# Self-attention steps in another order on TensorE, VectorE and ScalarE, and the rotation sums on VectorE

### What does this kernel compute?

```python
# l0a: self-attention with rotated queries and keys
q, k, v = split_heads(layernorm(x) @ in_proj_w.T)
q, k = rot(q), rot(k)     # ya = xa*cos - xb*sin ; yb = xa*sin + xb*cos
p = softmax(where(causal, q @ k.T * 0.25, min))
x = x + merge_heads(p @ v) @ out_proj_w.T
# l0f: the same without rotation, ahead of router and experts
n = layernorm(x)
q, k, v = split_heads(n @ w_qkv)
h = layernorm(n + merge_heads(softmax(masked(q @ k.T * 0.25)) @ v) @ w_o) * g1 + b1
```

### What does the change do?

On PE, the output projection of tile k-4 is issued ahead of the transposes of tile k-2, and the token transposes of the second half are issued between the key and query projections of the first half. ACT drains in a matching order, and masks the keys of the first half ahead of draining the second half's raw keys. On DVE, the residual addition comes behind the subtraction of the maxima, and the rotation sums run on DVE behind each pair of turns, no longer on POOL.

```diff
--- before.py
+++ after.py
@@ -536,7 +536,7 @@
         def _(pe):
             ln = [0]
 
-            def transpose_tokens(h):
+            def transpose_tokens(h, wait=True):
 
                 for t in range(h * TILES // 2, (h + 1) * TILES // 2):
                     pe.wait_ge(s_xn, ln[0] * TILES + t + 1)
@@ -547,6 +547,10 @@
                     if t % 2:
                         i.then_inc(s_fa, 1)
                 ln[0] += h
+                if wait:
+                    wait_transposed(h)
+
+            def wait_transposed(h):
                 pe.wait_ge(s_xt, (2 * ln[0] + 1 - h) * TILES // 4)
 
             def project_features(h, w, ring, src=XT):
@@ -762,10 +766,10 @@
                     on = lambda t: 0 <= t < TILES
                     if on(k + 1):
                         scores(k + 1)
+                    if on(k - 4):
+                        project_out(k - 4)
                     if on(k - 2):
                         transposes(k - 2)
-                    if on(k - 4):
-                        project_out(k - 4)
                     if on(k - 3):
                         values(k - 3)
                 pe.wait_ge(s["proj_filled"], TILES)
@@ -794,9 +798,10 @@
             s = st["l0a"]
             transpose_tokens(0)
             project_features(0, w[:, 1], ringA)
+            transpose_tokens(1, wait=False)
             project_features(0, w[:, 0], ringA)
             project_tokens(w[:, 2], ringA, XT, tiles=half_tiles(0))
-            transpose_tokens(1)
+            wait_transposed(1)
             pe.wait_ge(s_dd, ringD.fills)
 
             def start(scores):
@@ -1013,6 +1019,7 @@
                     if stage % 2 == 0:
                         if drain and stage == 2 * norms - 2 and pair == TILES // 2 - 1:
                             drain_transposed(0)
+                            drain_transposed(1)
                         deviation(pair)
 
             def deviation_rms():
@@ -1030,7 +1037,7 @@
 
             def drain_transposes(h):
 
-                for pair in range(max(1, h * TILES // 4), (h + 1) * TILES // 4):
+                for pair in range(max(2, h * TILES // 4), (h + 1) * TILES // 4):
                     drain_transposed(pair)
                 ln_x[0] += h
             ln_x = [0]
@@ -1231,11 +1240,11 @@
             for sl in range(CT):
                 act.wait_ge(s_cst[sl], len(range(sl, B, CT)) * 32)
             drain_features(0, raw[:, 0], ringA, s["raw_drained"])
+            drain_transposes(1)
             drain_features(0, raw[:, 1], ringA, s["raw_drained"])
             drain_values(0, ringA, s["kv_drained"])
-            drain_transposes(1)
+            mask_keys(s, 0)
             drain_features(1, raw[:, 0], ringB, s["raw_drained"])
-            mask_keys(s, 0)
             drain_features(1, raw[:, 1], ringB, s["raw_drained"])
             act.wait_ge(s_zero, 16)
 
@@ -1563,6 +1572,20 @@
                                           k(factor).unsqueeze(1).broadcast_to([P, BANK // S, S]), ALU.mult)
                 i.then_inc(st["l0a"]["turn_parts"], 1)
 
+            def add_turned(n):
+
+                mat, h, o = rotations()[n]
+                dve.wait_ge(st["l0a"]["turn_parts"], n + 1)
+                dve.tensor_tensor({"q": QT, "k": KT}[mat][:, o, h * BANK:(h + 1) * BANK], turned[:, n % 2, 0, :], turned[:, n % 2, 1, :],
+                                  ALU.add).then_inc(st["l0a"]["qk_ready"], 1)
+
+            def turn_both(n):
+
+                turn(n)
+                turn(n + 1)
+                add_turned(n)
+                add_turned(n + 1)
+
             def self_attention(s, resid, between):
                 heads = lambda x: x.rearrange("p (j n) -> p j n", n=S)
 
@@ -1606,11 +1629,11 @@
                     dve.wait_ge(s["proj_drained"], 2 * pair + 2)
 
                 for k in range(TILES + 1):
-                    if k >= 5:
-                        add_projected(k - 5)
                     if k < TILES:
                         maxes(k)
                         subtract_maxes(k)
+                    if k >= 5:
+                        add_projected(k - 5)
                     between(k)
                     if k >= 1:
                         sums(k - 1)
@@ -1643,12 +1666,12 @@
             layer_norms((X, XN, add_bank(X), None, s_xn))
             dve.wait_ge(s_xn, 2 * TILES)
             dve.wait_ge(s_zero, 16)
-            for n in range(4):
-                turn(n)
+            for n in (0, 2):
+                turn_both(n)
 
             def turn_rest(step):
-                for n in {0: (4, 5), 1: (6, 7)}.get(step, ()):
-                    turn(n)
+                if step < 2:
+                    turn_both(4 + 2 * step)
             add_last = self_attention(st["l0a"], X, turn_rest)
 
 
@@ -1934,14 +1957,6 @@
                 for n in range(maps + 1):
                     pool.wait_ge(s["w_split"], n + 1)
                     pool.tensor_tensor(kv_lo[:, n], w[:, n], kv_hi[:, n].bitcast(F32), ALU.subtract).then_inc(s["w_split"], 1)
-            def add_turned(s):
-
-                for n, (mat, h, o) in enumerate(rotations()):
-                    pool.wait_ge(s["turn_parts"], n + 1)
-                    dst = {"q": QT, "k": KT}[mat]
-                    pool.tensor_tensor(dst[:, o, h * BANK:(h + 1) * BANK], turned[:, n % 2, 0, :], turned[:, n % 2, 1, :], ALU.add)\
-                        .then_inc(s["qk_ready"], 1)
-
             def divide(s):
 
                 for t in range(TILES - 1):
@@ -1957,7 +1972,6 @@
                 split_ctx(st["l0x"], b)
             pool.wait_ge(st["l0x"]["o_drained"], UNITS)
             pool.memset(VD[:].rearrange("p b d -> p (b d)"), 0.0).then_inc(s_zmem, 1)
-            add_turned(st["l0a"])
             divide(st["l0a"])
             divide(st["l0f"])
```

### What does the profiler show before the change?

How to read it: one execution, slowest core, us unless ns; L and a number is a source line. 1 busy time by engine, 2 the same in 40 slices (tenths; PEclk the granted TensorE clock), 3 DMA queues, 4 the chain that set the end, 5 groups by cost and what they waited for, 6 DMA issues and landing times.

```text
span 1084.2 us, 20231 instructions
## 1 busy us (share of the span) xinstructions
PE 849.9 (78%) x7352; PEld 696.0 (64%) x7352; DVE 787.3 (73%) x1766; ACT 578.1 (53%) x1451; POOL 201.8 (19%) x242
## 2 busy tenths in 40 slices
PE   2699997756876619999998169999999744579896
PEld 2488885445454509999998036777777532468776
DVE  5288886586476636888885756888888669599995
ACT  1688883454253406777772137888888700124423
POOL 5000001341031050000005301111111092024324
PEclk9999999888888659999999686999999865699998
DMA  9123210110500034656633200111110400000001
GB/s 366 47 92 116 89 70 1 59 60 1 214 2 2 15 130 174 251 206 215 255 124 107 88 0 2 41 40 40 41 41 21 172 23 0 1 1 0 0 0 39
DMA packets 33074, 85.19 MB, mean 79 GB/s; under 512 B 5721, under 2 KB 15457, under 8 KB 28257
## 3 DMA queue, kind: packets, MB, share of 16 engines
q1 hardware_dynamic: 27376, 75.99, 19.4%
q0 software_dynamic: 1536, 4.20, 1.2%
q10 hardware_dynamic: 4080, 3.93, 1.1%
HBM read 62.61 MB, written 19.40 MB: 76 GB/s over the span
## 4 chain that ended last, share of the span: by engine, by line
PE 57%; DVE 22%; ACT 9%; issue 5%; POOL 3%; DMA 2%; SPq 0%; DVEq 0%; ACTq 0%; POOLq 0%
PE ps L578 20%; PE ps L901 8%; PE ps L610 7%; PE ps L557 5%; PE ps L616 4%; ACT e L1159 3%; PE ps L624 3%; PE ps L567 2%; DVE mx L1518 2%; DVE XN L1394 2%; POOL moe_in L1970 2%; DVE big_b L1902 1%; DVE big_b L1901 1%; DVE stat L1381 1%; PE ps L756 1%
## 5 line engine op out<-in xcount | busy, mean ns | idle before, releaser
L1159 ACT ACTIVATE e<-ps,mx 128x256 f32<-128x256 f32 x256 | 119.0, 476 | 38.5 <-DVE mx L1518 38.3
L610 PE MATMUL ps<-kts,QM 32*128 32x256 f32 x768 | 94.4, 417 | 10.8 <-ACT e L1159 4.5
L1518 DVE TENSOR_REDUCE mx<-ps 128x4 f32<-128x1024 f32 x64 | 78.3, 1225 | 28.6 <-PE ps L610 27.8
L610 PEld LDWEIGHTS ps<-kts,QM 32*128 32x128 f32 x768 | 57.3, 192 | 31.5 <-issue 17.8
L578 PE MATMUL ps<-ctx_hi,kv_hi 128*128 128x256 f32 x192 | 60.3, 314 | 21.8 <-POOL ctx_lo L1927 18.4
L1766 DVE TENSOR_TENSOR w_lo<-big_a,w_hi 128x1024 fp32r<-128x1024 f32 x60 | 73.0, 1223 | 3.8 <-ACT w_hi L1267 3.8
L1267 ACT ACTIVATE w_hi<-big_a 128x1024 fp32r<-128x1024 f32 x60 | 63.2, 1060 | 16.2 <-PE ps L901 15.9
L578 PE MATMUL ps<-xb_hi,w_hi 128*128 128x256 f32 x240 | 69.2, 289 | 3.0 <-DVE xb_lo L1749 1.6
L1298 ACT ACTIVATE gact<-ps,bb1s 128x256 f32<-128x256 f32 x120 | 50.4, 472 | 38.9 <-PE ps L578 22.3
L2010 POOL TENSOR_TENSOR mt_lo<-mt,mt_hi 128x512 fp32r<-128x512 f32 x32 | 44.4, 1420 | 132.2 <-ACT mt L1362 132.2
L557 PE MATMUL ps<-XT,weights 128*128 128x512 f32 x112 | 57.7, 669 | 13.4 <-ACT XT L1027 12.9
(11 more groups left out here) (237 smaller groups left out, 2658.5 us busy)
## 6 DMA issues: line engine op xcount, KB each, us to landing
big_a<-in_we SPq DMA_DIRECT2D x30, 1024.0 KB, 6.4
ctxs<-in_ctxT SPq DMA_DIRECT2D x16, 256.0 KB, 3.1
ctx_parts<-ctx_hi SPq DMA_DIRECT2D x16, 256.0 KB, 2.0
ctx_parts<-ctx_lo SPq DMA_DIRECT2D x16, 256.0 KB, 2.5
ctx_hi<-ctx_parts SPq DMA_DIRECT2D x16, 256.0 KB, 2.7
ctx_lo<-ctx_parts SPq DMA_DIRECT2D x16, 256.0 KB, 3.2
moe_in<-big_b SPq DMA_DIRECT2D x1, 3840.0 KB, 19.7
xs<-moe_in SPq DMA_DIRECT2D x15, 256.0 KB, 5.2
```

The source lines that it names most:

```text
L610: return pe.matmul(ps[:, bank, half * SK:(half + 1) * SK], QM[32 * r:32 * r + 32, mp, g, b * 2 * S:(b + 1) * 2 * S], kts[32 * r:32 * r + 3 ...
L1159: i = act.activation((e1, e2)[mp][:, u % 4, r * SK:(r + 1) * SK], ps[:, r, mp * SK:(mp + 1) * SK], ACT.Exp, bias=mx[:, u % 4, n:n + 1], ac ...
L1518: dve.tensor_reduce(mx[:, u % 4, 4 * hp:4 * hp + 4], ps[:, 2 * hp:2 * hp + 2, :].rearrange("p r (m n) -> p (r m) n", m=2), X_AXIS, ALU.max ...
```

### How fast was the old version?

| what | before |
|---|---|
| median of 3 runs | 1086.67 us (1086.58 to 1089.7) |
| the profiled execution: own time, span | 1086.02 us, 1084.2 us |
| PE busy in the span | 849.9 us (78%) |
| DVE busy | 787.3 us (73%) |
| ACT busy | 578.1 us (53%) |
| POOL busy | 201.8 us (19%) |
| chain that ended last | PE 57%, DVE 22%, ACT 9%, issue 5%, POOL 3%, DMA 2% |

### What did the forecast say?

Both self-attentions were taken as bound by a loop over several engines, none full. Steps 12.8 us, plus 1 (l0a start), plus 2 (l0f start), minus 2 (tails, clock) gave about 14 us: 1073 us, between 1066 and 1079.5.

### What happened to the run time?

The kernel now needs 2.7% less time.

The changed kernel takes 1059.32 us (median of four, 1057.1 to 1061.35) beside 1088.18 us for the kernel before in the same runs. The ratio is 0.9732, 95% interval 0.9701 to 0.9763: faster by about 29 us, twice the 14 us forecast and outside the range. The ratios in this document leave out executions in the slower state and are not quotients of the medians, so the two can differ a little.

A forecast was written before the change was run, and what follows sets the result against it.

The forecast's parts named there:

- The pipeline steps: Steps of both self-attentions: idleness before the residual addition vanishes, a step costs 4.23 us, 12.8 us go in all.
- The start of l0a: Ahead of l0a's pipeline: earlier transposes and masked keys, against swap transfers, turns and sums on DVE, gain 1 us net.
- The price of the sums: Eight rotation sums moved from POOL to DVE: 0.90 us each, at most 7.2 us added, half in the pipeline's first two steps.
- The start of l0f: Ahead of l0f's pipeline: earlier transposes remove PE's wait for the second half's tokens, about 2 us; 2 us net counted.
- The 2 us taken off for tails and clock: Deduction from the summed gain: 2 us lost to tails and to a lower clock.
- The slower case: Sums fully on DVE's path, projection makes PE wait for ScalarE's extraction, steps keep their length: 1090 us; chance of slower 0.05.

### Why was the prediction half right?

**The main cause of the outcome is the residual addition that begins a DVE step no longer.** Alone it takes the kernel to 0.9818 of the time before (0.9772 to 0.9864). The second is the order ahead of the pipelines, alone 0.9898 (0.9848 to 0.9947). The pipeline's part, on DVE and PE together, and that order gave 14.8 and 11.2 us by themselves, 26.0 us in all, and 25.5 us when both were in one kernel with the rotation sums still on POOL: they add up. The sums on DVE gave nothing by themselves that could be measured (0.9992, 0.9955 to 1.003). In the profiled executions the change gave 26.3 us, 12.5 us above the forecast of 13.8 us: 6.5 us of it lie at the start of l0a, 2.9 us at the start of l0f, 1.0 us in the steps, and 2.1 us where 2 us were to be lost.

**The pipeline steps: right.** The forecast was that the idleness of 1.88 to 3.43 us in front of each addition would vanish, a step would last 4.23 us, and 12.8 us would go. Steps of 4.08 us and 13.8 us were measured. The forecast named two moves for it; the one on DVE does it. With PE's order as before, three steps still take 12.19 us, since maxima and subtraction (2.5 us) give the projection time to finish. The wait of 3.43 us, which the forecast counted in full, belonged to a step of 7.65 us at a granted clock of 0.78; steps at 1.00 took 6.11 us and waited 1.88 us. After the change three steps take 12.19 and 12.18 us, at granted clocks of 0.90 and 0.91, and none of them is stretched like that.

**The start of l0a: the step that failed.** The forecast counted "1 us net for the start of l0a", holding that masks which come earlier meet the swap transfers and turns next, and that the sums load DVE by up to 7.2 us. From the cross-attention's end to the maxima of tile 4 the traces differ by 7.5 us. Three waits of PE make up most of it: for the first half's transposed tokens 2.04 us fell to 0.69 us, which the forecast did not count; for the second half's, 2.20 us went; and ahead of the first scores 3.41 us fell to 1.52 us. Together that is 5.4 us. The forecast saw that the first scores waited 3.41 us for masked keys, but did not ask when the next thing they need was ready: the rotated queries were done 3.2 us ahead of the masks (203.86 and 207.09 us). With only the masks moved, the wait of the first scores fell from 3.41 to 0.32 us. The clock gave 0.7 us on balance up to the first maxima: 1.5 us at sixteen projections (8.83 us before, 7.30 us after) and 0.9 us at the first scores, against 1.7 us that it took at the 32 projections behind the cross-attention (7.17 us before, 8.86 us after).

**The price of the sums: wrong, from a group that held stalls.** A product of two 128x512 operands was priced at 0.90 us from four that took 3.61 us together. In that group one product stands beside a POOL sum and takes 1.79 us; the others take 0.68 us. The sums on DVE cost 0.64 us each, 5.1 us in all, and by leaving POOL they gave back four stalls of 1.11 us, 4.4 us. So they load DVE by less than 1 us, not by 7.2 us, and in the whole change the first maxima of l0a come 1.3 us earlier than with the sums put back on POOL.

**The start of l0f: the wait right, the whole too small.** 2 us were forecast. From the last addition of l0a to the first maxima of l0f it is 4.9 us in the traces, and the same 4.9 us with only the order ahead of the pipelines changed. 2.2 us of it are the wait of PE for transposed tokens, as forecast. Another 1.6 us are sixteen projections that took 8.90 us in the profile of before and 7.30 us (3.70 and 3.60) after; the granted clock was 0.87 from 272 to 296 us before and 1.00 from 259 to 278 us after. Whether the order had a part in that stays open: in all five profiles with the old order here the stretch took 23.1 to 23.7 us, with some projections slowed, and in all three with the new one 18.8 to 19.3 us.

**The 2 us taken off for tails and clock: the tails cost less, and what the clock took or gave cannot be put down to the change.** In each attention the norm now begins 14.52 us behind the maxima of tile 7, where it began after 13.85 us in l0a and 13.81 us in l0f: 0.7 us each, though the granted clock there was 1.00 in l0f (0.88 before). PE's move does that, by its waits of 0.80 us for copied outputs: with the addition moved alone the norm begins after 12.47 us in both. The rest of the 2.1 us that l0f's tail is longer lies where the clock was 0.66 to 0.68, against 0.76 to 0.78 before. Elsewhere the clock gave, as at the start of l0a. Low stretches lie in another place in every profile, and there is one profile of each kernel, so none of this is put down to the change.

**The slower case did not come.** It took the sums to lie fully on DVE's path, and the projection to make PE wait for ScalarE's copies so that the steps keep their length. PE does wait for the copies, but only in the tails, as told above; the steps fell to 4.08 us.

What stays open: by medians the addition alone gave 20.8 us and both pipeline moves 14.8 us; the intervals overlap, and by spans the two differ by 2.2 us (1069.2 and 1071.4 us). So the times do not settle whether the PE move costs time in the end. In the traces it lengthens each tail by 2.05 us (14.52 us against 12.47 us with the addition moved alone); the whole change without it was not tried. And the profile of before, at 1086.02 us, is one of its quicker executions, so the spans show 26.3 us of the 28.9 us.

### What carries over to other kernels?

When an engine idles at the head of a step for something that other work of the same step could cover, put that work in front of it; here one move on the waiting engine did it, and the reordering of the producer lengthened the tail in the trace. Before a wait is written off as "the next one takes over", look up in the trace when the next one ended: the gap between the two is the gain. Price an instruction by the shortest and the median of its kind, not by a merged group, and look whether the long ones have a neighbour on another engine.

### What did the runs show of the hardware?

A DVE product with two operands in SBUF took 1.80 us beside a POOL sum and 0.686 us otherwise. Moving such a sum to DVE therefore cost almost nothing there: sixteen products and eight sums hold DVE for 16.1 us (16 x 0.684 + 8 x 0.64), the sixteen products beside the sums on POOL for 15.4 us (12 x 0.686 + 4 x 1.797).

The lower granted clock falls in another place from profile to profile: the same sixteen projections, with the same PE instructions in front of them, took 8.83 us in the kernel before and 7.13 us with the sums alone moved to DVE (granted clock 0.86 and 1.00 from 186 to 198 us), and the 32 projections ahead of them 7.17 and 10.18 us.
